# Seven block products for dz in a gated graph network, summed in the reset gate's PSUM banks

### What does this kernel compute?

```python
h = x                                    # 8 graphs x 1024 nodes x 256 features, float32
for _ in range(3):
    a = adj @ h                          # the same adjacency for in and out
    av = concat(a, a)
    z  = sigmoid(av @ w3.T + h @ u3.T + b)
    r  = sigmoid(av @ w4.T + h @ u3.T + b)
    hv = tanh(av @ w5.T + (r * h) @ u5.T + b)
    h  = (1 - z) * h + z * hv
out = layernorm(x + h)
```

### What does the change do?

dz's product is made by quarters as well (Z products): their sums of weights are made once by GpSimd, saved to DRAM and loaded again for each pair; the quarters of dz accumulate on top of r's sum in RX, RY, RZ after ScalarE has read that sum, or in VX and VZ, from where ScalarE copies them aside and VectorE adds them to RY, RW, RZ and RX. r is computed in parts, w5's quarters come later, V_from_h(0) is divided into two blocks around the last w5 quarter, and the high and low parts of C12 are no longer made in these turns. z's sigmoids wait for VectorE's last additions (Z0, Z1). In the second turn of a pair ScalarE copies P5 before it makes C11's high part. The reload of S4 waits for Z1 in place of VW.

```diff
-DONE = ("R1", "V1", "R5", "R6", "V5", "V6")
-KEPT = ("R1", "R5", "V1", "R6", "V5", "R7", "V6", "V7")
-WHOLE = ("RY", "RW", "VY", "VW")
+DONE = ("R1", "Z1", "R5", "R2", "R6", "Z5", "Z6", "V5", "Z7", "V1", "V6", "V2")
+KEPT = ("R1", "Z1", "R5", "r10", "R6", "Z5", "Z6", "V5", "r00", "R7", "Z7", "V1", "V6", "V7")
+WHOLE = ("Z11", "RY", "RW", "Z5", "VY", "VW", "Z0", "Z1")
...
+            def sums_of_dz():
+
+                pool.wait_ge(s_prep, 2 * EXCHANGE)
+                pool.wait_ge(s_C22, 1)
+                whole, total = dz_part[3], dz_part[1]
+                nc.gpsimd.tensor_tensor(whole, w_hi["dz"][:].rearrange("p a o -> p (a o)").bitcast(F32),
+                                        w_lo["dz"][:].rearrange("p a o -> p (a o)").bitcast(F32), ALU.add
+                                        ).then_inc(s_dz, 1)
+                blocks = whole.rearrange("p (a o) -> p a o", a=DT)
+                A11, A12, A21, A22 = (blocks[:, it, ot * P:(ot + 1) * P] for ot in range(DT) for it in (1, 0))
+                S1_w, S2_w, S3_w, S4_w = (total[:, i * P:(i + 1) * P] for i in range(4))
+                pool.wait_ge(s_dz, 1)
+                nc.gpsimd.tensor_tensor(S1_w, A21, A22, ALU.add).then_inc(s_dz, 1)
+                nc.gpsimd.tensor_tensor(S3_w, A11, A21, ALU.subtract).then_inc(s_dz, 1)
+                pool.wait_ge(s_dz, 3)
+                nc.gpsimd.tensor_tensor(S2_w, S1_w, A11, ALU.subtract).then_inc(s_dz, 1)
+                pool.wait_ge(s_dz, 4)
+                nc.gpsimd.tensor_tensor(S4_w, A12, S2_w, ALU.subtract).then_inc(s_dz, 1)
+                pool.wait_ge(s_dz, 5)
+                nc.gpsimd.tensor_scalar(dz_sums[0], total, 1.0, None, ALU.mult).then_inc(s_dz, 1)
+                pool.wait_ge(s_dz, 6)
+                nc.gpsimd.tensor_tensor(dz_sums[1], total, dz_sums[0].bitcast(F32), ALU.subtract).then_inc(s_dz, 1)
+                pool.wait_ge(s_dz, 7)
+                pool.dma_start(saved_dz, both_dz).then_inc(s_dz_saved, DMA)
+                pool.wait_ge(s_dz_saved, DMA)
+
+            sums_of_dz()
...
-                    return sums_of(weight_sums_in[:], w, low)[:, total[m] * P:(total[m] + 1) * P]
+                    cols = slice(total[m] * P, (total[m] + 1) * P)
+                    return dz_sums[low][:, cols] if w == "dz" else sums_of(weight_sums_in[:], w, low)[:, cols]
...
-                    quarter(VX, "w5", 1, C_parts(1, 1)).then_inc(s_split, 1)
+                    quarter(VX, "dz", 1, C_parts(1, 1)).then_inc(s_split, 1)
                     pe.wait_ge(s_sums_in, DMA * (p + 1))
                     pe.wait_ge(s_D_lo, nth_D(k, 1))
                     quarter(RY, "w4", 5, D_parts(1)).then_inc(s_split, 1)
@@ -796,7 +846,7 @@
                     pe.wait_ge(s_kept, nth_kept(k, "R1"))
                     S_block(RZ, 1, 0, False)
                     pe.wait_ge(s_C_lo[1][0], g + 1)
-                    quarter(RZ, "w4", 2, C_parts(1, 0), opens=False)
+                    quarter(RZ, "w4", 2, C_parts(1, 0), opens=False).then_inc(s_split, 1)
                     pe.wait_ge(s_kept, nth_kept(k, "R5"))
                     S_block(RY, 0, 0, False)
                     S_block(RW, 0, 1, False).then_inc(s_S, 1)
@@ -804,30 +854,55 @@
                     quarter(RY, "w4", 3, C_parts(0, 0), opens=False)
                     pe.wait_ge(s_D_lo, nth_D(k, 2))
                     quarter(RX, "w4", 6, D_parts(2), opens=False).then_inc(s_split, 1)
+                    pe.wait_ge(s_dz, 7)
+                    if p:
+                        pe.wait_ge(s_dz_in, DMA * p)
+                    quarter(VZ, "dz", 5, D_parts(1)).then_inc(s_split, 1)
+                    pe.wait_ge(s_kept, nth_kept(k, "Z1"))
+                    quarter(VX, "dz", 6, D_parts(2), opens=False).then_inc(s_split, 1)
                     pe.wait_ge(s_D, 4 * k)
                     quarter(VY, "w5", 5, D_parts(1)).then_inc(s_split, 1)
-                    pe.wait_ge(s_kept, nth_kept(k, "V1"))
-                    quarter(VZ, "w5", 2, C_parts(1, 0), opens=False)
                     pe.wait_ge(s_kept, nth_kept(k, "R6"))
                     pe.wait_ge(s_D_lo, nth_D(k, 3))
                     quarter(RX, "w4", 7, D_parts(3), opens=False).then_inc(s_R, 1)
+                    pe.wait_ge(s_kept, nth_kept(k, "Z6"))
+                    quarter(VX, "dz", 7, D_parts(3), opens=False).then_inc(s_split, 1)
                     pe.wait_ge(s_kept, nth_kept(k, "V5"))
                     quarter(VY, "w5", 3, C_parts(0, 0), opens=False)
-                    quarter(VX, "w5", 6, D_parts(2), opens=False).then_inc(s_split, 1)
+                    pe.wait_ge(s_kept, nth_kept(k, "r00"))
+                    quarter(RY, "dz", 3, C_parts(0, 0), opens=False).then_inc(s_Z, 1)
                     pe.wait_ge(s_kept, nth_kept(k, "R7"))
                     S_block(RX, 1, 1, False).then_inc(s_S, 1)
+                    pe.wait_ge(s_kept, nth_kept(k, "Z7"))
+                    quarter(VX, "w5", 1, C_parts(1, 1)).then_inc(s_split, 1)
                     pe.wait_ge(s_D_lo, nth_D(k, 4))
                     quarter(RX, "w4", 4, D_parts(4), opens=False).then_inc(s_R, 1)
+                    pe.wait_ge(s_whole, nth_whole(k, "Z11"))
+                    quarter(RZ, "dz", 2, C_parts(1, 0), opens=False)
+                    pe.wait_ge(s_kept, nth_kept(k, "V1"))
+                    quarter(VX, "w5", 6, D_parts(2), opens=False).then_inc(s_split, 1)
+                    quarter(VZ, "w5", 2, C_parts(1, 0), opens=False).then_inc(s_split, 1)
+                    pe.wait_ge(s_r, nth(g, 1))
+                    quarter(RX, "dz", 4, D_parts(4), opens=False).then_inc(s_Z, 1)
                     pe.wait_ge(s_kept, nth_kept(k, "V6"))
                     quarter(VX, "w5", 7, D_parts(3), opens=False).then_inc(s_Va, 1)
-                    do_Z(0)
+                    pe.wait_ge(s_whole, nth_whole(k, "VY"))
+                    pe.wait_ge(s_rh_lo, nth4(g, 0, 1))
+                    V_block(0, 0)
                     pe.wait_ge(s_kept, nth_kept(k, "V7"))
                     quarter(VX, "w5", 4, D_parts(4), opens=False).then_inc(s_Va, 1)
-                    do_Z(1)
-                    pe.wait_ge(s_whole, nth_whole(k, "VY"))
                     pe.wait_ge(s_whole, nth_whole(k, "VW"))
-                    V_from_h(0)
+                    V_block(0, 1).then_inc(s_V, 1)
                     V_from_h(1)
+
+                def V_block(c, a):
+
+                    for k in range(DT):
+                        for n, (w_, low) in enumerate(((w_hi, 0), (w_lo, 0), (w_hi, 1))):
+                            last_ = nc.tensor.matmul(slot[c][:, a, :], w_["u5"][:, k, a * P:(a + 1) * P],
+                                                     agg[:, c, low, k, :], start=False, stop=k == DT - 1 and n == 2,
+                                                     skip_group_check=True)
+                    return last_
...
-                    act.wait_ge(s_C11, g)
-                    C_hi(0, 0, Z)
+                    if pos != 1:
+                        act.wait_ge(s_C11, g)
+                        C_hi(0, 0, Z)
                     act.wait_ge(s_P[5], g)
                     act.wait_ge(s_op_lo["T4"], g)
                     copy(held_5, Y).then_inc(s_held5, 1)
+                    if pos == 1:
+                        act.wait_ge(s_C11, g)
+                        C_hi(0, 0, Z)
...
-                    C_hi(0, 1, Y)
                     act.wait_ge(s_P[4], g)
                     C_hi(1, 0, X)
                     act.wait_ge(s_split, nth_split(k, "R1"))
                     copy(RZ, RX).then_inc(s_kept, 1)
                     act.wait_ge(s_D, 4 * k - 2)
                     D_hi(2)
+                    act.wait_ge(s_dz, 5)
+                    act.wait_ge(s_res_free, n + 1)
+                    act.wait_ge(s_split, nth_split(k, "Z1"))
+                    copy(kept_Z1, VX).then_inc(s_kept, 1)
                     act.wait_ge(s_split, nth_split(k, "R5"))
                     copy(RW, RY).then_inc(s_kept, 1)
                     act.wait_ge(s_D, 4 * k)
                     D_hi(3)
                     D_hi(4)
-                    act.wait_ge(s_split, nth_split(k, "V1"))
-                    act.wait_ge(s_C_lo[0][1], g + 1)
-                    copy(VZ, VX).then_inc(s_kept, 1)
...
+                    def z_of(c):
+                        for a in range(DT):
+                            gate = nc.scalar.activation(slot[2 + c][:, a, :], slot[2 + c][:, a, :], ACT.Sigmoid,
+                                                        bias=bias[:, 0, a:a + 1])
+                        gate.then_inc(s_z, 1)
+
+                    def rh_hi_of(c):
+                        for a in range(DT):
+                            copy(rh_part(c, 0, False)[:, a, :], gates(c)[:, a, :]).then_inc(s_rh_hi, 1)
+
                     B11_hi()
                     act.wait_ge(s_prep, EXCHANGE * (g + 2))
+                    act.wait_ge(s_split, nth_split(k, "R2"))
+                    r_of(1, 0).then_inc(s_kept, 1)
```

(95 more changed lines are left out.)

### Where does the old version spend its time?

The page is one execution under the profiler, slowest core; times in us unless marked ns, Lnnn a source line. Parts: engine busy times, 40 slices in busy tenths (PEclk is TensorE's granted clock), DMA queues, the critical chain, the costliest instruction groups (busy, mean ns, idle before and its releaser), DMA issues.

```text
span 1130.4 us, 14324 instructions
## 1 busy us (share of the span) xinstructions
PE 1112.5 (98%) x5049; PEld 924.2 (82%) x5049; DVE 899.4 (80%) x1228; ACT 608.7 (54%) x1003; POOL 72.4 (6%) x100
## 2 busy tenths in 40 slices
PE   8999999999999999999999999999999999999995
PEld 8978888888888888888888888888888888888884
DVE  6998877878878778788786877887877778778776
ACT  6656555564444655746444556466444464655632
POOL 1000000000303000000032000000030200000004
PEclk9999999999999999999999999999999999999998
DMA  9574644656666456466654764644757656446542
GB/s 299 203 258 130 204 144 143 186 186 170 238 189 205 147 171 186 149 187 201 208 171 134 257 186 147 188 155 113 240 184 196 224 173 200 144 123 190 183 148 75
DMA packets 113532, 204.42 MB, mean 181 GB/s; under 512 B 9894, under 2 KB 27824, under 8 KB 112816
## 3 DMA queue, kind: packets, MB, share of 16 engines
q1 hardware_dynamic: 111120, 195.86, 55.4%
q0 software_dynamic: 2064, 7.35, 1.7%
q10 hardware_dynamic: 272, 0.26, 0.1%
HBM read 155.19 MB, written 15.73 MB: 151 GB/s over the span
## 4 chain that ended last, share of the span: by engine, by line
PE 91%; DVE 6%; ACT 1%; DMA 1%; issue 0%; SPq 0%; POOLq 0%; POOL 0%; DVEq 0%
PE slot L586 36%; PE slot L576 21%; PE slot L602 13%; PE slot L774 11%; PE slot L616 8%; PE slot L641 2%; DMA h_nodes<-in_adj_dram 1%; DVE hT L1198 1%; DVE rbuf L1295 1%; DVE rbuf L1201 1%; DVE node_tiles L1195 1%; DVE rbuf L1222 0%; DVE adj_ops L1195 0%; DVE adj_sums L1195 0%; PE slot L657 0%
## 5 line engine op out<-in xcount | busy, mean ns | idle before, releaser
L586 PE MATMUL slot<-adj_ops,node_tiles 128*128 128x512 f32 x1380 | 321.7, 389 | 1.9 <-ACT held L879 1.9
L586 PEld LDWEIGHTS slot<-adj_ops,node_tiles 128*128 128x128 f32 x1380 | 258.6, 188 | 57.5 <-ACT held L879 3.6
L586 PE MATMUL slot<-adj_sums,node_tiles 128*128 128x512 f32 x552 | 128.9, 389 | 0.0
L576 PE MATMUL slot<-agg,dzT_hi 128*128 128x512 f32 x384 | 126.0, 389 | 0.0
L586 PEld LDWEIGHTS slot<-adj_sums,node_tiles 128*128 128x128 f32 x552 | 103.6, 188 | 21.5
L774 PE MATMUL slot<-agg,u5T_hi 128*128 128x512 f32 x368 | 117.1, 389 | 0.0
L972 ACT ACTIVATE rbuf<-slot,bias 128x512 f32<-128x512 f32 x96 | 61.0, 686 | 57.0 <-PE slot L774 50.4
L879 ACT ACTIVATE held<-slot 128x512 f32<-128x512 f32 x69 | 41.3, 598 | 90.6 <-PE slot L586 90.4
L1201 DVE TENSOR_TENSOR rbuf<-rbuf,hT 128x1024 f32<-128x1024 f32 (+1 forms) x48 | 57.1, 1190 | 37.8 <-ACT rbuf L972 37.8
L616 PE MATMUL slot<-node_tiles,u3T_hi 128*128 128x512 f32 x256 | 86.6, 389 | 0.0
L576 PEld LDWEIGHTS slot<-agg,dzT_hi 128*128 128x128 f32 x384 | 72.1, 188 | 14.9
(11 more groups left out here) (162 smaller groups left out, 2019.0 us busy)
## 6 DMA issues: line engine op xcount, KB each, us to landing
adj_ops<-saved_A SPq DMA_DIRECT2D x45, 2048.0 KB, 10.1
adj_ops<-saved_S SPq DMA_DIRECT2D x16, 2048.0 KB, 8.7
h_nodes<-rbuf SPq DMA_DIRECT2D x368, 64.0 KB, 5.7
x_in<-in_x_dram SPq DMA_DIRECT2D x7, 1024.0 KB, 11.3
hT<-x_res SPq DMA_DIRECT2D x112, 64.0 KB, 2.0
x_res<-in_x_dram SPq DMA_DIRECT2D x7, 1024.0 KB, 5.8
out_dram<-x_res POOLq DMA_DIRECT2D x7, 1024.0 KB, 11.1
saved_A<-adj_ops SPq DMA_DIRECT2D x2, 2048.0 KB, 14.7
```

The source lines that it names most:

```text
L576: last = nc.tensor.matmul(ps[:, a, :], s, m, start=opens and n == 0, stop=closes and n == len(todo) - 1, skip_group_check=continues)
L586: last = nc.tensor.matmul(ps, node[:, low, cols], mov[:, k, :], start=not adds and k == n == 0, stop=k == KC - 1 and n == 2, skip_group_ch ...
```

### What were the times without the change?

| | before |
|---|---|
| time, median of 3 runs | 1131.22 us (1131.21 to 1131.9) |
| profiled execution | 1132.21 us, span 1130.4 us |
| TensorE (PE) busy | 1112.5 us, 98% of the span, 5049 matmuls |
| VectorE (DVE) busy | 899.4 us, 80% |
| ScalarE (ACT) busy | 608.7 us, 54% |
| GpSimd (POOL) busy | 72.4 us, 6% |
| waits of PE for the copy of a block product (held, L879) | 1.9 us in 4 waits, the longest 1.4 us |
| granted TensorE clock | 0.996 of full speed |

### Faster or slower?

The edit cost 0.76% of the run time.

| | before | after |
|---|---|---|
| time, median | 1131.51 us (1131.21 to 1131.9) | 1140.38 us (1139.15 to 1141.07) |
| ratio of after to before | | 1.0076, 95% interval 1.0063 to 1.0088 |
| span of the profiled execution | 1130.4 us | 1139.3 us |
| granted TensorE clock | 0.996 | 0.996 |

The changed kernel is 0.76% slower, 8.9 us. Here is the first part of its page: busy time, share of the span and instructions.

What follows compares the result with a forecast made beforehand. TensorE, 98% busy, was taken to bound the kernel. Waits of P1 lose 17.6 us against 10.9 us of matmuls and 1.9 us from P5's copy won: about 5 us slower, 1136 us, range 1124 to 1146.

Steps and rivals of the forecast that it cites:

- The saving: In each of 16 split turns, TensorE runs 21 matmuls in place of 24: 0.68 us each turn, 10.9 us together.
- P1, the next turn's first block product, waits behind z: At each split turn's end, P1 waits about 0.9 us, 1.1 with the restart; sixteen times, 17.6 us lost.
- P5's copy: ScalarE's earlier copy of P5 in the second turn of a pair: removes up to 1.9 us of waits.
- VectorE's update and P6's copy: After the split turn's end, both come later but keep about as much room as P1's delay gives them; no loss counted.
- The other side: Turn-end chain a microsecond shorter through VectorE and ScalarE overlap: P1 doesn't wait, 1119 us; chance of over 0.2% faster 0.27.

Runs made afterwards that it cites:

- run 5001: No follow-up run: the words say that TensorE in the changed kernel executed 5001 matmuls in place of 5049; the changed kernel took 1140.38 us.

### Why the forecast of slower came out, and where its sum fell short

The forecast was 5 us slower (1136 us, 1124 to 1146) and the kernel is 8.9 us slower. The main cause is a wait of TensorE at the end of each of the 16 split turns (those in which the products of the weights are made by quarters), 1.02 us each. The steps of the forecast:

**The saving.** It was said that 3 of 90 matmuls go from each of the 16 split turns, 0.227 us each, 10.9 us. TensorE did run 5001 in place of 5049 matmuls. With two edits to the changed kernel, ScalarE making the candidate's first half ahead of z's sigmoids and most of the reload of S4 issued sooner, it took 1121.4 us, ratio 0.9908 to the kernel before. In that run the stretch of an ordinary split turn from its first quarter to the next turn's first block product took 25.16 us in place of 25.84: 0.68 us less, so the three matmuls count in full. The 10.4 us of the whole launch also hold the gain of P5's copy and the loss in the first split turn (both below).

**The main cause: P1, the next turn's first block product, waits behind z.** It was said that z's sigmoids now end a chain through VectorE's additions, that ScalarE makes the candidate only after them, and that the next turn's first block product, which needs the candidate's bank, would wait 0.9 us, 1.1 with the restart. Measured: 16 waits in which TensorE stood idle for 0.73 us; from start to start P1 came 0.89 us late, 1.02 us with the slower distances behind it, 16.3 us in all against the 10.9 won. The layout of the chain was right, and 17.6 us was a little too much. This is the cause of the slowdown: with only the candidate moved ahead of z's sigmoids on ScalarE, all 16 waits vanished and each ordinary split turn became 1.02 us shorter; with one addition of 0.6 us left out on VectorE instead, each turn became 0.6 us shorter, and the kernel took 1132.1 us, ratio 0.9997 in place of 1.0076. The sum that the candidate's first half needs was ready at about 434.4 us in the turn looked at, before z's first sigmoid at 434.81 and well before the candidate at 437.10; what held the candidate was its place in ScalarE's program behind z, not its own data. The busy shares hide this: ScalarE is 55% busy, and yet sets the end of the turn.

**P5's copy.** Up to 1.9 us was granted. Alone in the kernel before it gave 1.2 us (0.1 to 2.3). By that run's trace the block products of the four turns won 1.7 us, and the rest of the first of these turns lost 0.5.

**What the sum left out.** Two terms were missing, and they make most of the difference between 5 and 8.9 us. The first: S4 is a 2 MB sum of adjacency blocks, A22 a 2 MB block that P4, the last block product of a turn, multiplies. The reload of S4 was put off until z's last addition, so that its 2 MB, with the next x behind them in the last split turn of a pair, run into A22's transfer. In the changed kernel P4 waited in three turns, 2.5 us together, and their block products took about 3 us longer in all. Two of the three (2.4 us of the longer time) follow a reload of S4: with 7/8 of the reload issued sooner and nothing else changed, these two waits were gone and the kernel took 1140.0 us, ratio 1.0064. The third follows none and stayed in part. The forecast did not look at transfers at all. The second: in the first split turn TensorE waited 0.8 us for VectorE's low part of D1, and that turn took 1.5 us more than its like. Part of it goes with GpSimd, which makes dz's sums there. The timelines of GpSimd and of VectorE in the changed kernel, and of VectorE in the kernel before with P5's copy alone moved, where GpSimd ran nothing at this place:

```profile
87.38 1.30 POOL L585 TENSOR_TENSOR x_res<-dzT_hi,dzT_lo 128x512 f32<-128x512 f32 x1 [82.68 <-DMA h_nodes<-rbuf]
...
91.14 1.51 POOL L599 TENSOR_SCALAR dz_sums<-x_res 128x512 fp32r<-128x512 f32 x1
```

```profile
87.89 1.33 DVE L1297 TENSOR_TENSOR agg<-held,agg 128x512 fp32r<-128x512 f32 x1 [0.70 <-ACT agg L954]
89.14 0.68 DVE L1300 TENSOR_TENSOR slot<-held,slot 128x512 f32<-128x512 f32 x1
...
91.25 1.05 DVE L1297 TENSOR_TENSOR adj_ops<-adj_whole,adj_ops 128x512 fp32r<-128x512 f32 x1
```

```profile
87.85 0.69 DVE L1199 TENSOR_TENSOR agg<-held,agg 128x512 fp32r<-128x512 f32 x1 [0.70 <-ACT agg L879]
...
90.58 0.69 DVE L1199 TENSOR_TENSOR adj_ops<-adj_whole,adj_ops 128x512 fp32r<-128x512 f32 x1
```

Two operations that read two SBUF tensors took 1.33 and 1.05 us in place of 0.69 while GpSimd ran; one that reads a PSUM bank between them took 0.68. The Trainium skill, "SBUF — State Buffer", in the section "SBUF: two separate sides", states that a VectorE operation with two SBUF inputs and a GpSimd operation that reads SBUF exclude each other on a shared pair of ports. The first of these rows agrees: it ended at 89.22, 0.54 us behind GpSimd's 88.68. The second does not, since it ended at 92.30, ahead of GpSimd's 92.65, though spans of GpSimd are rough; nor does a longer one right behind it, at 92.23, which also reads two SBUF tensors and took 1.21 us, against 1.22 where GpSimd was idle. The two rows are 1.0 us longer together than in the kernel with P5's copy alone, whose first split turn still took 0.5 us more than in the kernel before. So of the 1.5 us about 1.0 goes with dz's sums and 0.5 with P5's copy (an estimate from these rows); no run moved the sums alone.

**VectorE's update and P6's copy.** They were said to come later with room enough left. So it was: behind P1's wait the block products of the ordinary split turns took 19.17 us, the 0.13 us of P1's own restart and no more.

**The other side.** It was said that with a chain shorter by a microsecond P1 wouldn't wait and the time would be 1119 us. No run shortened the chain by that much. But to take P1's wait away was not enough: with the candidate moved ahead of z, and the chain as long as it was, the kernel took 1132.9 us, the same as before (ratio 0.9997). P1, and with it the issue of A22, came about 1 us sooner, the reload of S4 did not, so that A22's issue followed it by 4.5 us in place of 5.6. P4 waited 6.4 us in six turns, and behind the two longest pauses the clock fell. Only with S4's reload moved forward too did it come to 1121.4 us. Without P1's wait, the sooner reload took the ratio from 0.9997 to 0.9908, about 10 us; with P1's wait in place it was 1.0076 against 1.0064, which the intervals don't tell apart.

### What carries over to other kernels?

When work is taken from the bounding engine and handed to others, write out the last few microseconds of the stretch in the order in which each engine executes them, and look for the instruction that frees the next stretch's first buffer: on an engine that runs in order it must not stand behind newly delayed work, however low that engine's busy share is. A buffer that is held longer also delays the transfer that refills it; count the distance to the next large transfer in the queue. And take away one limit at a time, but judge an edit again once the next limit is gone: the sooner reload looked worthless behind one wait and was worth some 10 us without it.

### What did the runs show of the hardware?

In the changed kernel with the candidate moved ahead of z, a pause of 2.29 us of TensorE ahead of P4 had a price behind it: the granted clock was 1.00 up to it and 0.54 and 0.61 in the two stretches of 2 us after it, near the lower of its two levels of 1.2 and 2.4 GHz, and P4, which took 2.96 us at full clock behind a pause of 0.45 us, took 4.53 us. The second longest pause of that kernel, 2.16 us, had the same behind it: its P4 took 4.57 us. The 16 pauses of 0.73 us and a pause of 1.56 us ahead of P4 in the changed kernel, whose P4 took 2.99 us, did not have it. The Trainium skill, "TensorE: Matmul & The Clock Gate", in the section "HAM oscillation — how this bites in real kernels", tells of a kernel where a wait for a transfer lets the clock drop, so that the products behind it start slow; the 2.29 us pause agrees with it, and the shorter ones show that not every such wait does.

The transfers of 2 MB landed later in company: 10.1 us after their issue in the median before and 11.2 after. With the candidate moved ahead of z, A22 took 12.2 us in a turn where S4 had been issued 4.5 us ahead of it, and 15.7 us where the 1 MB of the next x had been issued between the two.
